# The last of eight down passes in a quantised transformer layer: other PSUM banks, another order of scaling and storing

## The chip, the cores and the metric

The kernel runs on the 8 cores of one Trainium2 chip, with no traffic between cores: core 2b + d computes half of the rows of batch b. The metric is the device time of the slowest core, in microseconds. A core has TensorE (PE), VectorE (DVE), ScalarE (ACT), GpSimd (POOL), SyncE (SP, which here only issues transfers) and 16 DMA engines.

## The reference

A layer of width 2048 on input [4, 2048, 2048], an attention part and a feed-forward part, each between two normalisations:

```python
x = x + layernorm(attention(layernorm(x), wq, wk, wv, wo))   # 32 heads of 64, 8 kv heads, rope, causal
...
Wg = (gate_w - 128) * gate_scale[:, None]      # [8192, 2048], integers 0..255
Wu = (up_w - 128) * up_scale[:, None]
Wd = (down_w - 128) * down_scale[:, None]      # [2048, 8192]
h = silu(layernorm(x) @ Wg.T) * (layernorm(x) @ Wu.T)
x = x + layernorm(h @ Wd.T)
```

The part of interest is the last: `h @ Wd.T` for the core's 1024 rows, scaled by `down_scale`, normalised over 2048 columns, added to x.

## The kernel before

**Phases.** Projections, attention and the output product take up to about 700 us. The gate and up products follow, in NGRP = 62 groups; each group forms two block results in three PSUM banks (`chain_bank`: even groups banks 0 to 2, odd groups 4 to 6) by Strassen-Winograd's seven products. ACT copies five intermediate sums out (semaphore `copied`), DVE and POOL add them (`c_dve`, `c_pool`). Then come NPASS = 8 down passes, 0 to 7; FULL = 7 is the last one's number. Units of h that don't fit are stored to the DRAM buffer `hscr` (`hs_st`) and loaded again.

**A down pass.** Pass i multiplies one quarter of the 8192 hidden entries (i // 2) with one half of the output columns (i % 2: columns 0 and 1 of four 512-wide columns in even passes, 2 and 3 in odd ones), again by seven products of half blocks. One "product" of a token tile of 128 rows is 8 matmuls of 128x128 by 512 columns. `STEPS_D = [1, 5, 6, 3, 7, 2, 4]` is the order of the seven; each runs over the four token tiles of a half, X products in banks 0 to 3, O products in banks 4 to 7. DVE reads each pair of banks (`read`, semaphore `rd`, 14 a pass, `dn` is PE's count) and adds it to the fp32 accumulator `acc` in SBUF. Between the reads DVE makes the weight sums T1 to T4 and the h sums S1 to S4, each of two SBUF blocks (`t_sum`, `s_sum`, placed by the dictionary `plan`), in time for PE's `operands`. POOL issues the loads of the next pass's weights, ACT takes off their zero point (in pass 0, DVE does: `zero_d`).

**The accumulator.** It holds 8 token tiles t by 4 columns q, `acc(c, q, t)`, 128x512 each. Columns 0 and 1 get their last addition in pass 6, columns 2 and 3 in pass 7.

**The last pass.** It goes tile by tile: for g in 0 to 3, PE does products 1, 5, (4 of tile g - 1), 6, 3, 2, 7, and at the end 2 and 4 of tile 3. Their banks come from `last_bank`: X is bank g % 2, Y is 4, Z is 6. DVE reads s1, s2, z2, y (`last_read`), ACT copies z1, s3, s4 to a stage in SBUF (`read`, `rd_act`) and POOL adds the stage to `acc` (`add`, `pool_add`), in the order `LAST_READS`. So each g finishes tiles g and g + 4.

**Scaling, normalising, storing.** Each of the 32 blocks is multiplied by `down_scale` (`dsc_b`): columns 0 and 1 by POOL (`scale`, `y_pool`), columns 2 and 3 by DVE (`scaled`, `y_dve`), in SBUF. DVE takes the statistics (`stats`, `finish`), ACT makes the factor and normalises (`final`). For the first NACC = 5 tiles of the order `TILES` POOL then issues a DMA that adds the tile to the residual already in DRAM (`accumulate`, semaphore `ac_st`). For the other three, the residual is loaded to `xr` by SP (the second and third into the place of finished tiles, after the wait for their `ac_st`), ACT adds the shift, DVE multiplies and adds (`residual`), and SP stores it.

Of the kernel before, what the change touches and what calls it, by code (L numbers as in the profile page):

```python
# [46 lines left out]
NACC = 5  # L47
# [90 lines left out]
def build_nc():  # L138
# [28 lines left out]
    with ExitStack() as top:  # L167
# [12 lines left out]
        def vf(off, cols, parts=128):  # L180
# [64 lines left out]
                c.acc.rearrange("p (u r) -> p u r", r=512)[:, 0:25:8],  # L245
                c.acc.rearrange("p (u r) -> p u r", r=512)[:, 1:26:8]]
# [125 lines left out]
def last_bank(c, g, name):  # L372
    return bank(c, {"X": g % 2, "Y": 4, "Z": 6}[name])
# [52 lines left out]
TILES = [0, 1, 4, 2, 5, 6, 7, 3]  # L426
SCALED = [0, 4, 1, 5, 2, 6, 7, 3]
# [11 lines left out]
def sp_program(c, e):  # L439
# [96 lines left out]
    for n in range(3):  # L536
# [7 lines left out]
    e.wait_ge(s.out_st, 6 * 16)  # L544
# [5 lines left out]
def pool_program(c, e):  # L550
# [156 lines left out]
    e.wait_ge(s.rd, 14 * FULL)  # L707
    for g in range(4):
        if g == 0:
            add(0)  # L710
            scale(SCALED[0])
            scale(SCALED[1])
            add(1)
        else:
            add(3 * g - 1)
            if g == 3:
                scale(SCALED[6])
            add(3 * g)
            if g < 3:
                scale(SCALED[2 * g])  # L720
            if g == 2:
                accumulate(0)
            if g == 3:
                accumulate(1)
            scale(SCALED[7 if g == 3 else 2 * g + 1])
            if g == 3:
                accumulate(2)
            add(3 * g + 1)
    accumulate(3)
    accumulate(4)  # L730
# [5 lines left out]
def pe_program(c, e):  # L736
# [299 lines left out]
    e.wait_ge(s.rd, 14 * FULL)  # L1036
    for g in range(4):
# [47 lines left out]
def act_program(c, e):  # L1085
# [227 lines left out]
    for g in range(1, 4):  # L1313
        read(3 * g - 1)
        read(3 * g)
        if g == 1:
            final(0)
# [633 lines left out]
```

## Time and profile before

| | us |
|---|---|
| median of 3 runs | 1887.34 (1886.72 to 1889.29) |
| the profiled execution's own time | 1885.9 |
| its span, core 1 (the slowest) | 1884.4 |
| spans of cores 0 to 7 | 1879.4, 1884.4, 1883.7, 1878.0, 1884.2, 1877.4, 1881.9, 1875.1 |
| PE busy, core 1 | 1776.7 (94%) |
| VectorE busy | 1203.4 (64%) |
| ScalarE busy | 1043.9 (55%) |
| GpSimd busy | 565.2 (30%) |

The profile shows one execution. Times of instructions are from the start of the core's span. A core's span is less than the execution's time by what lies around it, 1.5 us here. Matmul durations overlap, so the pace of PE is read from the length of a stretch and its count. An engine's idle time counts only where something that ends late waits for it.

### The profile page before, as it was taken

The page shows a single profiled execution, that of the slowest core. Times are in us where ns is not written, and L with a number is a line of the kernel's source. Part 1 is how long each engine was busy: PE and PEld are TensorE (multiplying, and loading weights), DVE is VectorE, ACT ScalarE, POOL GpSimd, SP SyncE. Part 2 cuts the span into 40 slices and gives each one's busy share as a digit, 9 for nine tenths or more (in the row PEclk, how much of TensorE's full clock was granted, in tenths as well). Part 3 has the DMA queues.
Part 4 walks back from the last instruction along what each step waited for, and adds up shares of the span by engine and source line. Part 5 has one row for each costly group of instructions (what it writes and reads, how often), then busy time and mean ns, then how long its engine had stood idle before and what let it go on. Part 6 is the DMA issues. An engine that isn't in the chain of part 4 may idle for free.

```text
span 1884.4 us, 28707 instructions; the slowest of 8 cores (1875.1 to 1884.4 us)
## 1 busy us (share of the span) xinstructions
PE 1776.7 (94%) x9188; PEld 872.0 (46%) x9188; DVE 1203.4 (64%) x1805; ACT 1043.9 (55%) x1201; POOL 565.2 (30%) x771
## 2 busy tenths in 40 slices
PE   4899999999989999999999999999999999999992
PEld 2345666666534444444444444444443444444440
DVE  5686788888647775555555555555556656565786
ACT  3452788888962236666666666666663333332433
POOL 1010333333330004444444444444444000000063
PEclk9899999999999999999999999999999999999996
DMA  9882323333196645555555655544447585857619
GB/s 205 197 188 57 57 46 68 68 69 68 46 160 189 190 90 110 107 107 107 109 111 112 112 112 111 105 90 85 90 82 134 90 179 90 179 89 165 149 19 205
DMA packets 135570, 214.11 MB, mean 114 GB/s; under 512 B 78049, under 2 KB 96865, under 8 KB 129409
## 3 DMA queue, kind: packets, MB, share of 16 engines
q0 software_dynamic: 33552, 126.96, 39.7%
q1 hardware_dynamic: 101874, 85.32, 16.4%
q8 instruction: 79, 1.29, 0.3%
q14 instruction: 65, 0.53, 0.1%
HBM read 286.18 MB, written 29.36 MB: 167 GB/s over the span
## 4 chain that ended last, share of the span: by engine, by line
PE 83%; DMA 7%; ACT 3%; issue 3%; DVE 2%; POOL 0%; DVEq 0%; ACTq 0%; SPq 0%; POOLq 0%
PE ps L983 40%; PE ps L1015 17%; PE ps L901 6%; PE ps L861 6%; PE ps L881 5%; PE ps L818 4%; PE ps L770 3%; DMA slab<-hscr 3%; ACT slab L1177 2%; PE ps L757 2%; DMA slab<-xb 1%; DMA slab<-out 1%; DMA slab<-wk_p 1%; DMA slab<-wv_p 1%; DMA out<-slab 1%
## 5 line engine op out<-in xcount | busy, mean ns | idle before, releaser
L983 PE MATMUL ps<-slab 128*128 128x512 bf16 x3472 | 749.9, 379 | 1.6 <-ACT slab L1232 1.6
L983 PEld LDWEIGHTS ps<-slab 128*128 128x128 bf16 x3472 | 339.5, 98 | 411.8 <-issue 2.6
L1015 PE MATMUL ps<-slab 128*128 128x512 bf16 x1792 | 391.5, 381 | 14.8 <-DVE slab L1582 4.7
L1232 ACT COPY slab<-ps 128x512 f32<-128x512 f32 x310 | 179.5, 584 | 213.6 <-PE ps L983 212.9
L1177 ACT ACTIVATE slab<-ps 128x1024 bf16<-128x1024 f32 (+1 forms) x288 | 274.5, 976 | 41.7 <-PE ps L861 37.8
L1015 PEld LDWEIGHTS ps<-slab 128*128 128x128 bf16 x1792 | 175.5, 98 | 230.8 <-issue 23.9
L1224 ACT ACTIVATE slab<-slab,qt 128x2048 bf16<-128x2048 bf16 x124 | 241.5, 1994 | 56.2 <-DMA slab<-wg_p 30.4
L1275 ACT ACTIVATE slab<-slab,qt 128x4096 bf16<-128x4096 bf16 x28 | 103.8, 3709 | 241.7 <-DMA slab<-wd_p 241.7
L596 POOL TENSOR_TENSOR slab<-slab,mask_s 128x128 bf16<-128x128 bf16 (+1 forms) x320 | 121.0, 389 | 266.7 <-ACT slab L1177 265.4
L1580 DVE TENSOR_TENSOR slab<-ps,slab 128x512 f32<-128x512 f32 x62 | 42.9, 692 | 223.2 <-PE ps L983 213.9
L861 PE MATMUL ps<-slab 65*128 65x512 bf16 (+7 forms) x768 | 165.8, 317 | 17.3 <-ACT slab L1177 16.8
L1718 DVE TENSOR_TENSOR slab<-ps,slab 128x1024 f32<-128x1024 f32 x82 | 100.3, 1223 | 105.2 <-PE ps L1015 104.8
L881 PE MATMUL ps<-slab 128*128 128x512 bf16 (+7 forms) x768 | 165.0, 316 | 1.3 <-POOL slab L596 1.2
L637 POOL TENSOR_TENSOR slab<-slab 128x512 f32<-128x512 f32 x62 | 106.9, 1724 | 170.6 <-ACT slab L1232 170.5
L818 PE MATMUL ps<-slab 128*128 128x256 bf16 x1024 | 148.8, 274 | 4.6 <-DVE qt L1379 4.6
L649 POOL DMA_DIRECT2D slab<-wd_p x64 | 34.2, 540 | 301.8 <-PE ps L1015 193.8
L640 POOL TENSOR_TENSOR slab<-slab 128x512 f32<-128x512 f32 x62 | 81.3, 1311 | 110.1 <-ACT slab L1232 110.1
L818 PEld LDWEIGHTS ps<-slab 128*128 128x128 bf16 x1024 | 94.4, 98 | 40.8 <-issue 5.8
L1487 DVE RECIPROCAL slab<-ps 64x512 f32<-64x512 f32 x32 | 107.4, 3355 | 8.2 <-PE ps L881 7.1
L901 PE MATMUL ps<-slab 128*128 128x512 bf16 x512 | 110.7, 379 | 0.0
L861 PEld LDWEIGHTS ps<-slab 65*128 65x128 bf16 x768 | 68.9, 98 | 60.2 <-issue 36.9
L881 PEld LDWEIGHTS ps<-slab 128*128 128x128 bf16 x768 | 66.3, 97 | 53.9 <-issue 3.4
(134 smaller groups left out, 1803.3 us busy)
## 6 DMA issues: line engine op xcount, KB each, us to landing
slab<-wg_p POOLq DMA_DIRECT2D x64, 512.0 KB, 8.1
slab<-wu_p POOLq DMA_DIRECT2D x64, 512.0 KB, 8.2
slab<-wd_p POOLq DMA_DIRECT2D x64, 512.0 KB, 9.3
slab<-xb SPq DMA_DIRECT2D x16, 1024.0 KB, 6.9
hscr<-slab SPq DMA_DIRECT2D x24, 512.0 KB, 10.5
slab<-hscr SPq DMA_DIRECT2D x24, 512.0 KB, 20.1
slab<-wq_p POOLq DMA_DIRECT2D x8, 1024.0 KB, 8.7
slab<-xown SPq DMA_DIRECT2D x8, 1024.0 KB, 7.4
```

Of the source, the lines that this page charges most:

```text
L596: ins = e.tensor_tensor(out=view, in0=view, in1=c.mask_s[:, None, :].broadcast_to((128, n, 64)), op=OP.mult)
L637: own.inc(e.tensor_tensor(out=cp[3], in0=cp[3], in1=cp[4], op=OP.add))
L818: ins = e.matmul(bank(c, q_bank(g, p))[:, 0:256], c.xown_t[:, dm * 1024 + p * 128:dm * 1024 + (p + 1) * 128], c.wq[g % 2][:, dm * 256:(dm ...
L861: ins = e.matmul(bank(c, 2 * (i % 2) + b)[:, off:off + n], c.kT[:, g * 2048 + cc * 128:g * 2048 + (cc + 1) * 128], c.qT[g % 2][:, at:at + ...
L881: ins = e.matmul(bank(c, 4 + ch)[:, q0 - ch * 512:q0 - ch * 512 + n], c.v[:, vcol:vcol + 128], c.p[i % PS][:, b * 512 + off:b * 512 + off ...
L901: return e.matmul(bank(c, (p * 4 + j) % 6), c.attT[:, dm * 1024 + p * 128:dm * 1024 + (p + 1) * 128], c.wo[j][:, dm * 512:(dm + 1) * 512], ...
L983: ins = e.matmul(bank(c, chain_bank(n, name)), weight(n, wn)[:, k * 128:(k + 1) * 128], tokens(tn, k), start=(k == 0 and m not in AFTER), ...
L1015: ins = e.matmul(dst, token_block(c, i // 2, an)[:, k, a * 128:(a + 1) * 128], weight_block(c, i, bn)[:, k * 512:(k + 1) * 512], start=(k ...
L1177: e.activation(out=c.p[i % PS][:, c0:c1], in_=bank(c, 2 * (i % 2), 2)[:, c0:c1], func=ACT.Exp, bias=0.0, scale=1.0).then_inc(s.exp_done, 1)
L1224: e.activation(out=w, in_=w, func=ACT.Identity, bias=c.zpv, scale=1.0).then_inc(s.w_z, 1)
L1232: e.copy(out=c.cp[n % 2][m], in_=bank(c, chain_bank(n, PRODUCTS[m][0]))).then_inc(s.copied, 1)
L1487: own.inc(e.reciprocal(out=c.rden[nr:nr + 64, 0:512], in_=bank(c, 4)[dr:dr + 64, :]))
```

## The change

In the last pass X, Y and Z products get two banks each. DVE adds columns 2 and 3 of the first four tiles in place in PSUM and scales them from there. POOL scales columns 0 and 1 from within pass 6 on, and DVE takes five of their statistics in pass 6. PE waits for less ahead of pass 0 and ahead of pass 7. Six tiles are stored by accumulating DMAs, two through the residual buffer. The diff, cut to its core:

```diff
-NACC = 5
+NACC = 6
...
         c.xr = [vf(192 * KB, 2048).rearrange("p (q r) -> p q r", q=4),
-                c.acc.rearrange("p (u r) -> p u r", r=512)[:, 0:25:8],
-                c.acc.rearrange("p (u r) -> p u r", r=512)[:, 1:26:8]]
+                c.acc.rearrange("p (u r) -> p u r", r=512)[:, 0:25:8]]
...
 def last_bank(c, g, name):
-    return bank(c, {"X": g % 2, "Y": 4, "Z": 6}[name])
+    return bank(c, {"X": (4, 5)[g % 2], "Y": (0, 2)[g % 2], "Z": (7, 1)[g % 2]}[name])
...
-TILES = [0, 1, 4, 2, 5, 6, 7, 3]
-SCALED = [0, 4, 1, 5, 2, 6, 7, 3]
+TILES = [0, 4, 1, 5, 2, 6, 3, 7]
+SECOND = [(0, 3)] + [x for g in (1, 2, 3) for x in ((g - 1, 2), (g + 3, 3), (g, 3), (g + 3, 2))] + [(3, 2), (7, 3), (7, 2)]
+SCALED = [(t, 1) for t in range(NP)] + [(t, 0) for t in range(NP)]
...
@@ sp_program @@
-    for n in range(3):
+    for n in range(NP - NACC):
         t = TILES[NACC + n]
         if n:
-            e.wait_ge(s.ac_st[n - 1], 16)
+            e.wait_ge(s.ac_st[0], 16)
...
@@ pool_program @@
-    def scale(t):
-        for q in range(2):
-            e.tensor_tensor(out=acc(c, q, t), in0=acc(c, q, t), in1=c.dsc_b[0][:, q * 512:(q + 1) * 512],
-                            op=OP.mult).then_inc(s.y_pool, 1)
+    def scale(n):
+        t, q = SCALED[n]
+        if t % 4 == 0:
+            e.wait_ge(s.rd, 14 * (FULL - 1) + 8 + 2 * (n // 4))
+        e.tensor_tensor(out=acc(c, q, t), in0=acc(c, q, t), in1=c.dsc_b[0][:, q * 512:(q + 1) * 512],
+                        op=OP.mult).then_inc(s.y_pool, 1)
...
     e.wait_ge(s.dq_in[0], 16)
-    e.wait_ge(s.rd, 14 * FULL)
...
-    accumulate(3)
-    accumulate(4)
+    for n in range(15):
+        scale(n)
+    add(0)
+    scale(15)
+    for g in range(1, 4):
+        add(3 * g - 2)
+        add(3 * g - 1)
+        if g >= 2:
+            accumulate(2 * g - 3)
+        add(3 * g)
+        accumulate(2 * g - 2)
+    add(10)
+    accumulate(5)
...
@@ pe_program @@
-    e.wait_ge(s.copied, 5 * NGRP)
-    e.wait_ge(s.c_dve, 2 * NGRP)
+    e.wait_ge(s.copied, 5 * NGRP - 5)
+    e.wait_ge(s.c_dve, 2 * NGRP - 2)
     for i in range(FULL):
         for k, name in enumerate(STEPS_D):
             operands(i, name)
+            if i == 0 and k == 1:
+                e.wait_ge(s.copied, 5 * NGRP)
+                e.wait_ge(s.c_dve, 2 * NGRP)
...
-    e.wait_ge(s.rd, 14 * FULL)
+    e.wait_ge(s.rd, 14 * FULL - 2)
     for g in range(4):
...
         operands(i, 5)
-        if g >= 1:
-            e.wait_ge(s.rd_z2, g)
+        if g == 1:
+            e.wait_ge(s.rd, 14 * FULL)
+        if g >= 2:
+            e.wait_ge(s.y_dve, SECOND.index((g - 2, 3)) + 1)
...
             operands(i, 2)
-            if g >= 1:
-                e.wait_ge(s.rd_y, g)
+            if g == 0:
+                e.wait_ge(s.rd, 14 * FULL)
+            if g == 2:
+                e.wait_ge(s.y_dve, SECOND.index((0, 2)) + 1)
...
     operands(i, 2)
-    e.wait_ge(s.rd_y, 3)
+    e.wait_ge(s.y_dve, SECOND.index((1, 2)) + 1)
...
@@ act_program @@
     read(0)
-    read(1)
     for g in range(1, 4):
+        read(3 * g - 2)
+        if g >= 2:
+            final(2 * g - 3)
         read(3 * g - 1)
         read(3 * g)
-        if g == 1:
-            final(0)
-        if g == 2:
-            final(1)
-            final(2)
-        if g == 3:
-            final(3)
-        read(3 * g + 1)
-    for n in range(4, NP):
+        final(2 * g - 2)
+    read(10)
+    for n in range(5, NP):
         final(n)
...
@@ dve_program @@
             t_sum(0, "T1")
+            s_sum(0, "S1")
             zero_d("B22")
             t_sum(0, "T2")
-            s_sum(0, "S1")
-            zero_d("B21")
     results(NGRP - 1)
...
-            plan[(0, 0, 0)] = [("S", 0, "S2")]
+            plan[(0, 0, 0)] = [("S", 0, "S2"), ("Z", 0, "B21")]
...
-    e.wait_ge(s.hs_st[11], 32)
+    plan[(FULL - 1, 5, 1)] = [("J", n, "") for n in (0, 1, 2)]
+    plan[(FULL - 1, 6, 1)] = [("J", n, "") for n in (3, 4)]
     for i in range(FULL):
+        if i == 1:
+            e.wait_ge(s.hs_st[11], 32)
...
+    def first_half(n):
+        e.wait_ge(s.y_pool, n + 1)
+        stats(*SCALED[n])
...
@@ dve_program, last_read @@
-        into = target(c, 1, block, g, 1)
-        e.tensor_tensor(out=into, in0=last_bank(c, g, x), in1=into, op=OP.add).then_inc(sem, 1)
+        into, ps = target(c, 1, block, g, 1), last_bank(c, g, x)
+        e.tensor_tensor(out=into if name in ("s1", "s2") else ps, in0=ps, in1=into, op=OP.add).then_inc(sem, 1)
...
@@ dve_program, scaled @@
+        src = acc(c, q, t)
         if t < 4:
-            e.wait_ge(s.rd_y if q == 2 else s.rd_z2, t + 1)
+            e.wait_ge(s.sum_y if q == 2 else s.sum_z2, t + 1)
+            src = last_bank(c, t, "Y" if q == 2 else "Z")
         elif t == 7 and q == 2:
-            e.wait_ge(s.rd_s4, 1)
+            e.wait_ge(s.sum_s4, 1)
+            src = last_bank(c, 3, "X")
...
-        e.tensor_tensor(out=acc(c, q, t), in0=acc(c, q, t), in1=c.dsc_b[1][:, (q - 2) * 512:(q - 1) * 512],
+        ins = e.tensor_tensor(out=acc(c, q, t), in0=src, in1=c.dsc_b[1][:, (q - 2) * 512:(q - 1) * 512],
...
@@ dve_program, the loop of the last pass, only the lines after the change @@
     for g in range(4):
         last_read(g, "s1")
         if g == 0:
             t_sum(FULL, "T3")
             t_sum(FULL, "T4")
+        else:
+            scaled(g - 1, 2)
+            scaled(g + 3, 3)
+            second_half(g - 1, 2)
+            second_half(g + 3, 3)
+            finish(g - 1)
         last_read(g, "s2")
+        if g < 3:
+            first_half(5 + g)
         last_read(g, "z2")
+        scaled(g, 3)
+        if g:
+            scaled(g + 3, 2)
+            second_half(g, 3)
+            last_read(g, "y")
+            second_half(g + 3, 2)
+            first_half(11 + g)
+            finish(g + 3)
+            if g < 3:
+                first_half(9 + g)
+        else:
+            second_half(g, 3)
+            first_half(8)
+            last_read(g, "y")
+            first_half(9)
+    first_half(15)
+    scaled(3, 2)
+    scaled(7, 3)
+    second_half(3, 2)
+    finish(3)
+    second_half(7, 3)
     last_read(3, "s4")
+    scaled(7, 2)
+    second_half(7, 2)
     finish(7)
     residual(6)
     residual(7)
```

Before, DVE's order in group g was s1, the statistics of columns 0 and 1 and the finish of tile g - 1 (from g = 2 on also the rest of tile g + 2), s2, z2, y, then scaling and statistics of columns 2 and 3 of tile g; POOL's was the group's adds with two tiles' scalings between them, `accumulate(0)` in g = 2 and `accumulate(1)` and `(2)` in g = 3.

## Rows read from the trace of the kernel before

**Rows 1.** PE in order of time, core 1: start us, us, what [idle before]

```profile
1424.70 21.75 PE L983 MATMUL ps<-slab 128*128 128x512 bf16 x100
1451.14 98.47 PE L1015 MATMUL ps<-slab 128*128 128x512 bf16 x448 [4.70 <-DVE slab L1582]
...
1747.17 48.51 PE L1015 MATMUL ps<-slab 128*128 128x512 bf16 x224 [0.99 <-DVE slab L1718]
1797.37 33.23 PE L1015 MATMUL ps<-slab 128*128 128x512 bf16 x152 [1.70 <-DVE slab L1718]
...
1845.68 7.03 PE L1015 MATMUL ps<-slab 128*128 128x512 bf16 x24 [3.42 <-DVE slab L1765]
```

**Rows 2.** The same, core 7, then core 4

```profile
1444.12 195.23 PE L1015 MATMUL ps<-slab 128*128 128x512 bf16 x896 [3.55 <-DVE slab L1582]
...
1448.06 98.34 PE L1015 MATMUL ps<-slab 128*128 128x512 bf16 x439 [5.07 <-DVE slab L1582]
```

**Rows 3.** In order of time: two weight loads of pass 0

```profile
1451.52 0.15 PEld L1015 LDWEIGHTS ps<-slab 128*128 128x128 bf16 x1 [0.28 <-issue]
...
1454.08 0.15 PEld L1015 LDWEIGHTS ps<-slab 128*128 128x128 bf16 x1 [0.28 <-issue]
```

**Rows 4.** VectorE in order of time ahead of pass 0

```profile
1436.74 2.28 DVE L1648 TENSOR_TENSOR slab<-slab 128x4096 bf16<-128x4096 bf16 x1
...
1444.03 3.35 DVE L1674 TENSOR_TENSOR slab<-slab 128x4096 bf16<-128x4096 bf16 x1
...
1447.31 2.28 DVE L1520 TENSOR_SCALAR slab<-slab 128x4096 bf16<-128x4096 bf16 x1
1449.51 0.68 DVE L1580 TENSOR_TENSOR slab<-ps,slab 128x512 f32<-128x512 f32 x1
```

**Rows 5.** Chain of work that ended last, its last part

```profile
1842.46 11.04 DMA out<-slab
...
1853.56 16.02 DMA slab<-out
```

**Rows 6.** All engines in order of time, last pass

```profile
1792.33 1.23 DVE L1718 TENSOR_TENSOR slab<-ps,slab 128x1024 f32<-128x1024 f32 x1 [2.16 <-PE ps L1015]
...
1805.45 2.07 DVE L1765 TENSOR_TENSOR slab<-ps,slab 128x512 f32<-128x512 f32 x3
...
1815.23 2.10 ACT L1303 ACTIVATE slab<-slab,nmr,rstd 128x2048 f32<-128x2048 f32 x1
...
1830.59 1.22 POOL L700 DMA_DIRECT2D out<-slab  x1
...
1847.44 1.28 DVE L1778 TENSOR_TENSOR slab<-slab 128x512 f32<-128x512 f32 x2
```

**Rows 7.** DMA queues, 1842.5 to 1884.4: packets, MB, share of engines

```profile
q0 software_dynamic: 2144, 4.19, 65.6%
q1 hardware_dynamic: 2162, 4.69, 36.3%
```

**Rows 8.** DMA queue and issue (us to landing), 1830.6 to 1839

```profile
q0 software_dynamic: 528, 1.05, 77.9%
...
out<-slab POOLq DMA_DIRECT2D x1, 1024.0 KB, 8.4
```

**Rows 9.** Groups by line, 1797 to 1885: busy us, mean ns

```profile
L691 POOL TENSOR_TENSOR slab<-slab 128x512 f32<-128x512 f32 x16 | 23.9, 1580 | 0.0
...
L1783 DVE BATCH_NORM_STATS2 qt<-slab 128x6 f32<-128x512 f32 x32 | 20.4, 679 | 0.2
L1778 DVE TENSOR_TENSOR slab<-slab 128x512 f32<-128x512 f32 x16 | 17.4, 1120 | 0.7 <-DVE slab L1765 0.7
...
L1765 DVE TENSOR_TENSOR slab<-ps,slab 128x512 f32<-128x512 f32 x17 | 11.4, 682 | 5.4 <-PE ps L1015 5.1
...
L1657 DVE TENSOR_TENSOR slab<-slab 128x4096 bf16<-128x4096 bf16 x1 | 3.4, 3354 | 0.0
```

**Rows 10.** The page's groups, whole span

```profile
L1487 DVE RECIPROCAL slab<-ps 64x512 f32<-64x512 f32 x32 | 107.4, 3355 | 8.2 <-PE ps L881 7.1
```

More of the change, by code:

```diff
@@ L530, in sp_program @@
         e.wait_ge(s.x2_st[k], 4 * 16)
-    for n in range(3):
+    for n in range(NP - NACC):
         t = TILES[NACC + n]
         if n:
-            e.wait_ge(s.ac_st[n - 1], 16)
+            e.wait_ge(s.ac_st[0], 16)
         e.dma_start(out=c.xr[n], in_=c.out[t * 128:(t + 1) * 128, :].rearrange("p (q r) -> p q r", q=4)).then_inc(s.xr_in[n], 16)
-    for n in range(3):
+    for n in range(NP - NACC):
         t = TILES[NACC + n]
@@ L543, in sp_program @@
         e.wait_ge(s.ac_st[n], 16 if TILES[n] < 4 else 32)
[L544 removed]
+    e.wait_ge(s.out_st, 4 * 16)
 def pool_program(c, e):
@@ L706, in pool_program @@
     e.wait_ge(s.dq_in[0], 16)
-    e.wait_ge(s.rd, 14 * FULL)
[L708 to L715, printed above, removed]
-            if g == 3:
[L717 to L720, printed above, removed]
-            if g == 2:
[L722 to L728, printed above, removed]
-    accumulate(3)
-    accumulate(4)
+    for n in range(15):
[11 more added lines that the diff above has]
+    accumulate(5)
 def pe_program(c, e):
@@ L1719, in read, with stats @@
         ins.then_inc(s.rd, 1)
+    def stats(t, q):
+        own.inc(e.bn_stats(out=c.ystat[:, t * 24 + q * 6:t * 24 + q * 6 + 6], in_=acc(c, q, t)))
+    def first_half(n):
+        e.wait_ge(s.y_pool, n + 1)
+        stats(*SCALED[n])
     plan = {}
@@ L1750, in dve_program @@
                 for what, x, name in plan.get((i, k, p), []):
-                    (s_sum if what == "S" else t_sum)(x, name)
+                    if what == "S":
+                        s_sum(x, name)
+                    elif what == "T":
+                        t_sum(x, name)
+                    elif what == "Z":
+                        zero_d(name)
+                    else:
+                        first_half(x)
     def last_read(g, name):
         x, done, block, sem = {"s1": ("X", s.l1, "C11", s.rd_s1), "s2": ("X", s.l6, "C12", s.rd_s2),
-                               "z2": ("Z", s.l3_, "C12", s.rd_z2), "y": ("Y", s.l2, "C11", s.rd_y),
-                               "s4": ("X", s.l4, "C21", s.rd_s4)}[name]
+                               "z2": ("Z", s.l3_, "C12", s.sum_z2), "y": ("Y", s.l2, "C11", s.sum_y),
+                               "s4": ("X", s.l4, "C21", s.sum_s4)}[name]
         e.wait_ge(done, g + 1)
@@ L1763, in last_read, with second_half @@
             e.wait_ge(s.rd_s1, g + 1)
-        into = target(c, 1, block, g, 1)
-        e.tensor_tensor(out=into, in0=last_bank(c, g, x), in1=into, op=OP.add).then_inc(sem, 1)
-    scaled_so_far = []
+        into, ps = target(c, 1, block, g, 1), last_bank(c, g, x)
+        e.tensor_tensor(out=into if name in ("s1", "s2") else ps, in0=ps, in1=into, op=OP.add).then_inc(sem, 1)
     def scaled(t, q):
+        src = acc(c, q, t)
         if t < 4:
-            e.wait_ge(s.rd_y if q == 2 else s.rd_z2, t + 1)
+            e.wait_ge(s.sum_y if q == 2 else s.sum_z2, t + 1)
+            src = last_bank(c, t, "Y" if q == 2 else "Z")
         elif t == 7 and q == 2:
-            e.wait_ge(s.rd_s4, 1)
+            e.wait_ge(s.sum_s4, 1)
+            src = last_bank(c, 3, "X")
         else:
             e.wait_ge(s.pool_add, LAST_READS.index((t - 4, "s4" if q == 2 else "s3")) + 1)
-        e.wait_ge(s.dq_in[1], 16)
-        e.tensor_tensor(out=acc(c, q, t), in0=acc(c, q, t), in1=c.dsc_b[1][:, (q - 2) * 512:(q - 1) * 512],
-                        op=OP.mult).then_inc(s.y_dve, 1)
-        scaled_so_far.append((t, q))
-    def stats(t, q):
-        own.inc(e.bn_stats(out=c.ystat[:, t * 24 + q * 6:t * 24 + q * 6 + 6], in_=acc(c, q, t)))
-    def early(t):
-        e.wait_ge(s.y_pool, 2 * SCALED.index(t) + 2)
-        for q in range(2):
-            stats(t, q)
-    def late(t, qs=(2, 3)):
-        for q in qs:
-            scaled(t, q)
-        for q in qs:
-            e.wait_ge(s.y_dve, scaled_so_far.index((t, q)) + 1)
-            stats(t, q)
+        if (t, q) == SECOND[0]:
+            e.wait_ge(s.dq_in[1], 16)
+        ins = e.tensor_tensor(out=acc(c, q, t), in0=src, in1=c.dsc_b[1][:, (q - 2) * 512:(q - 1) * 512],
+                              op=OP.mult)
+        ins.then_inc(s.y_dve, 1)
+    def second_half(t, q):
+        e.wait_ge(s.y_dve, SECOND.index((t, q)) + 1)
+        stats(t, q)
     def finish(t):
```

36 lines of the change are left out of this document (3 added, 33 removed).

## The prediction

> **What bounds the kernel now.** I read the core's PE instructions in order of time first, because the edit touches only the seam between two phases and the last of eight passes. PE runs on at 48.51 us for 224 matmuls (28 products of eight), 1.73 us a product [rows 1]. The places where it stops are few: 4.70 us before the first down pass, 1.70 us before the last one, and 3.42 us near the end of that one. On other cores the first stop is 3.55 and 5.07 us [rows 2]; core 4, with the longer, and core 1 are the slow ones (1884.2 and 1884.4 us against core 7's 1875.1). After the 4.70 us stop PE came back at half its rate: eight weight loads stand 0.43 us apart instead of 0.216 [rows 3], the rate of the lower of its two clock levels (1.2 GHz), and it cost 1.63 us more. On core 7, which stopped for 3.55 us, 896 matmuls follow in 195.23 us [rows 2], full pace from the first on.
>
> Then I read what PE waited for at the seam. VectorE, not the products, was late: after the last product of the gate/up phase (1446.45, the end of the first of [rows 1]) it still had a zero point and two results to do [rows 4].
>
> Last I read the end. PE's last matmul ends at about 1854, yet the span ends at 1884.4. The chain of waits there goes through an accumulating store, a 16.02 us residual load of the third residual tile and its store [rows 5]. The reader should see in the DMA rows of 1842.5 to 1884.4 that both queues' packets together took 101.9% of the 16 engines' time there [rows 7]: from 1842.46 on the tail is a heap of transfers, not a latency. Tile 0 was normalised at 1817.3, but POOL issued its accumulating store only at 1830.59 [rows 6]: POOL stood behind its adds and sixteen scalings.
>
> **The head: the first product waits for group 60 only, the sums are reordered.** Product 1 of pass 0 writes banks 0 to 3; group 61 holds 4 to 6. So PE may go on at 1446.5. It waits again before product 5, 4 x 1.73 = 6.9 us later, at 1453.4. VectorE must by then have done sum T1, S1, the zero point of B22, T2 and the two results. From 1436.7 (T1's start in the timeline) with 2.28 for T1 and T2, 3.35 for S1, 1.2 to 2.3 for the zero point and 0.6 for each result [rows 4], the results end at 1447.7 to 1449.5, at least 3.9 us before they are needed. If that cover were gone, each us later is a us of PE. The zero point of B21, moved into pass 0, takes 2.28 behind S2 and is needed only by T4 and product 2, over 20 us on. The wait for the last h store, moved to pass 1, frees VectorE's first read, but PE did not wait for that. The two stores, the weight loads of POOL and all later loads are issued on the same counters of PE and so move with it. Gain: 4.70 + 1.63 = 6.3 us on this core, taken whole, since every later pass keeps its waits; other cores gain 3.3 to 7. The bounds are 4.7 (the clock falls anyway, later) and 6.7 (with the small gap at the issue).
>
> **The seam into the last pass.** PE no longer waits 1.70 us for the last read of pass 6, as its first two products go to banks 4 and 7. What is late next is VectorE. Before, the second read of bank X of tile 0 ended at about 1806.1 [rows 6], just when PE came to product 7. Now VectorE has five statistics more before that (0.62 apiece, 3.1 us) where it idled 2.16 us ahead of the last pair's read [rows 6]. And POOL now scales from the end of pass 6's reads on, beside T1, T2, T3 and T4. Such a sum of two SBUF blocks takes 2.28 alone [rows 4] and 3.35 with POOL busy [rows 9]: 1.07 us for each of up to four. The order of ends, with half of that in each: read 1794.3, T2 1797.2, read 1798.4, two statistics 1799.6, s1 1800.3, T3 1803.1, T4 1806.0, s2 1806.9. Product 7 of tile 0 starts at 1804.5 with no contention and 1808.4 with all of it; I take 1807.1, since POOL's instructions leave gaps. It started at 1806.2 before, so the 1.70 us saved are spent again, and 0.9 more.
>
> Rule and row side by side: beside the same busy POOL, scalings with two SBUF operands took 1.12 us on average and sums with a PSUM operand 0.68 [rows 9]; undisturbed, two scalings took 1.28 together, 0.64 each [rows 6]. The Trainium skill (VectorE: DVE Perf Modes, The TRN2 errata) gives a PSUM source 120 cycles of fixed cost against 58 for SBUF at 0.96 GHz, which speaks against keeping sums in PSUM. By that rule alone the nine scalings that now read PSUM would lose 0.6 us in all, an estimate; by the rows they gain 4.0.
>
> **Inside the last pass.** VectorE's sixteen scalings took 17.4 us [rows 9]: nine now read PSUM (0.68), seven stay (1.12): 14.0, a gain of 3.4 to 4.0. Five of 32 statistics move out: 3.1. In-place sums into PSUM have no row. Their bounds are nothing extra (0.68, the nearest: same operands, other target) and the longest VectorE row on 512 columns of PSUM, a reciprocal of 3.36 [rows 10]; I take 0.68. A middle group then needs four sums 2.7, four scalings 3.6, seven statistics 4.3, two finishes 1.3, dependency gaps 0.3: 12.2 us, against PE's seven products, 12.1. VectorE keeps up, with one to two us of slack at each of PE's waits for s1 and s2, so I cost further stalls at 0 (bound 3). From product 7 of tile 0 there are 23 products, 39.8 us: PE ends at 1847.0 where it ended at 1854.
>
> **POOL and the stores.** All these are times before the head's shift. POOL has 15 of 16 scalings behind it by about 1805. Tile 0: its chain ends with product 2 (before product 7), column scaling and finish on VectorE at 1815.9, normalised by ACT at 1819.4 (1.3 us of small steps and 2.10, [rows 6]), store issued 1819.6 instead of 1830.6. It lands 8.4 us later [rows 8], at 1828.0. Only then is the second residual load issued; the first residual tile loads long before. Tile 4's store waits for ACT and POOL's adds and goes at 1829.0. From there the load of the second residual tile, five accumulating stores and two plain stores remain. Before, from 1842.46 to 1884.4, it was 4 accumulating stores, 1.5 loads and 3 stores in 41.9 us. By [rows 7] an accumulating tile costs 65.6% of 41.9 us for 4.19 MB, 6.9 us per tile of 1.05 MB, a plain one 36.3% for 4.69 MB, 3.4 us. One more of the first, half a load and one store fewer: +6.9 - 1.6 - 3.4 = +1.9, so 43.7 us: 1829.0 + 43.7 = 1872.7. Are the engines never idle? Arrivals by the order of ACT and POOL: 1831.7, 1841, 1843.8, 1850 to 1852, plain stores from 1856; work handed in keeps them busy to 1845.7 when the 1841 one comes, and so on. The last tile's own chain (finish about 1854.7, residual sum to 1860, store of 3 to 6) ends by 1866, so it is hidden under the heap. If a gap of 3 opens, the end moves by 3.
>
> **The sum.** Span 1884.4; tail 1884.4 - 1872.7 = 11.7; head 6.3; together 18.0: span 1866.4. This execution took 1885.9, 1.5 over its span: 1867.9; the median of the runs is 1.4 above that execution: 1869.3. I say 1869.
>
> **The rivals.**
> *Only the head pays* (11%): the accumulating stores come no sooner, since VectorE falls behind in each group (its load equals PE's) or ACT's copies wait on POOL's adds; the sum of the transfers is nearly the same, so the end does not move. For it: 12.2 against 12.1. Against: the 13 us in which tile 0 lay finished. Time 1887.3 - 6.3 = 1881; with half the tail gain 1875.
> *The transfers run faster once spread* (10%): the engines were only full because all was due at once and neighbours loaded the same memory; one accumulating store alone showed 77.9% of 8.4 us, 6.6 us of work [rows 8]. Then the end is PE's chain: 1847.0 plus 9 for the last finish and residual, plus 6 for a store: 1862, less 6.3: span 1855.7, time 1859.
> *Slower* (6%): the sums in place. Nine of them (z2 and y of four tiles, s4 of the last) stand on VectorE's path. Each us more costs about nine; with 3 us of slack and 18 us to lose, it decides at 0.68 + 21/9 = 3.0 us a sum. At 3.36, 9 x 2.68 = 24 - 3 = 21 more: 1890. For it: no row of VectorE writes PSUM. Against: all 512-column rows with a PSUM operand and a plain add are 0.68.
> *Nothing* (4%): gain at the head and a loss of the same size behind it, 1885 to 1889.
> *As forecast* (69%): 1863 to 1876.
>
> **How the numbers follow.** A difference under about 0.2% (3.8 us) can't be told from none in this kernel. My forecast, the head alone and the fast case lie beyond it: faster 0.90, same 0.04, slower 0.06. The likeliest case's range comes from the unknowns: product 7 at 1804.5 to 1808.4 (-2.6, +1.3), stalls 0 to 3, head -0.4 to +1.6, transfers +-4 (an estimate: twice the 8.4 less 6.6 us by which a store alone outlasts its work). To leave out no more than 2 in 10 it goes to 1860 and 1880.
>
> **What would show it.** Head: PE's stop before line 1015's first matmul gone, full clock there. Seam: PE starts the last pass without a stop, then waits about 2 us for s1 and s2 of tile 0, and T2 to T4 at 3.3 us. In-place sums: rows of 0.68 with a PSUM target. Scalings from PSUM 0.68. PE's stop of 3.42 gone. First accumulating store about 11 us nearer the pass's start, DMA near 100% for 44 us up to the end. The forecast fails if the DMA share shows holes between stores, if the in-place sums cost over 2 us, or if ACT is late with its finals so that the first stores come after 1825 less the shift.

## The result, and the profile after

| | before | after |
|---|---|---|
| median | 1887.24 us | 1871.9 us |
| profiled execution | 1885.9 us | 1872.51 us |
| its span (slowest core, core 1 in both) | 1884.4 us | 1871.0 us |
| spans of cores 0 to 7 | see before | 1856.5, 1871.0, 1859.2, 1869.9, 1859.1, 1864.9, 1868.9, 1857.6 us |

The ratio is 0.9912 (95% interval 0.9883 to 0.9942), 16 to 17 us less; forecast were 18. Some executions of any kernel here are some per cent longer, with a lower granted clock on the cores of a die (one of these four, at 2128.1 us; without it the median is 1871.3), and they are left out of all medians and differences below, while the ratios of e1 to e4 still count two of the kernel before (1907 and 1911 us) and that of e2 four of its own (1900 to 1906).

**PE in order of time, core 1** (answers to [rows 1]: start, length, what, [idle before]), then core 2 (answers to [rows 2]):

```profile
1442.77 96.86 PE L1008 MATMUL ps<-slab 128*128 128x512 bf16 x448
1541.93 98.54 PE L1008 MATMUL ps<-slab 128*128 128x512 bf16 x448 [2.31 <-DVE slab L1712]
...
1739.19 51.96 PE L1008 MATMUL ps<-slab 128*128 128x512 bf16 x240 [1.26 <-DVE slab L1714]
1791.52 5.34 PE L1008 MATMUL ps<-slab 128*128 128x512 bf16 x24 [0.36 <-DVE slab L1780]
1798.39 39.87 PE L1008 MATMUL ps<-slab 128*128 128x512 bf16 x184 [1.54 <-DVE slab L1780]
```

```profile
1441.42 193.55 PE L1008 MATMUL ps<-slab 128*128 128x512 bf16 x896
```

Pass 0 follows the gate/up phase with no stop. On core 2, 896 matmuls (four passes) run in 193.55 us, and on core 1 half as many in 96.86: that is full pace. The last pass starts inside the stretch from 1739.19, so the stop of 1.70 us is gone; 0.36 and 1.54 us come back at products 6 and 7 of its first tile. Behind them 23 products run unbroken (39.87 us), and the stop of 3.42 us is gone. PE ends at 1838.3. Pass 6 began at 1747.17 before and begins at 1739.19 now, 8.0 us earlier: that is the shift by which times of the last pass are compared below. Not all of it is the change's (see the account of the head).

**All engines in order of time, last pass, core 1** (answers to [rows 6]):

```profile
1791.29 3.08 DVE L1651 TENSOR_TENSOR slab<-slab 128x4096 bf16<-128x4096 bf16 x1
...
1794.30 3.35 DVE L1654 TENSOR_TENSOR slab<-slab 128x4096 bf16<-128x4096 bf16 x1
...
1798.77 0.68 DVE L1780 TENSOR_TENSOR ps<-ps,slab 128x512 f32<-128x512 f32 x1
1799.62 0.69 DVE L1795 TENSOR_TENSOR slab<-ps,slab 128x512 f32<-128x512 f32 x1 [0.17 <-DVE ps L1780]
...
1803.99 0.68 DVE L1795 TENSOR_TENSOR slab<-slab 128x512 f32<-128x512 f32 x1
...
1807.66 2.10 ACT L1304 ACTIVATE slab<-slab,nmr,rstd 128x2048 f32<-128x2048 f32 x1
...
1810.43 1.24 POOL L704 DMA_DIRECT2D out<-slab  x1 [2.78 <-ACT slab L1304]
...
1819.62 1.32 POOL L704 DMA_DIRECT2D out<-slab  x1
```

The first two rows are T3 and T4 of the last pass; the third is a sum left in PSUM, the next two are scalings from PSUM and from SBUF. ACT has normalised tile 0 at 1809.8 and POOL issues its store at 1810.43, 0.7 us later and 20.2 before the 1830.59 of the kernel before, 12.2 when the shift is taken off; then the pair that follows at 1819.62.

**Groups by line, 1785 to 1871** (answers to [rows 9]: busy us, mean ns | idle before):

```profile
L695 POOL TENSOR_TENSOR slab<-slab 128x512 f32<-128x512 f32 x7 | 12.8, 1855 | 0.1
...
L1780 DVE TENSOR_TENSOR ps<-ps,slab 128x512 f32<-128x512 f32 x9 | 6.2, 687 | 2.1 <-PE ps L1008 2.1
L1795 DVE TENSOR_TENSOR slab<-ps,slab 128x512 f32<-128x512 f32 x9 | 6.2, 686 | 0.6 <-DVE ps L1780 0.2
...
L1795 DVE TENSOR_TENSOR slab<-slab 128x512 f32<-128x512 f32 x7 | 4.8, 685 | 1.9 <-POOL slab L688 1.9
```

All sixteen scalings take 0.69 us on average, whatever their source.

**DMA queues from the second accumulating store to the end** (answers to [rows 7]: packets, MB, share of 16 engines), then the same time in four stretches (us; PE, PEld, DVE, ACT, POOL busy; granted clock, DMA share, GB/s):

```profile
q0 software_dynamic: 2763, 5.36, 66.5%
q1 hardware_dynamic: 1360, 3.15, 20.3%
```

```profile
1819.60:1850.00 30.40, 18.66 (x87) 8.22 (x85) 25.12 (x45) 19.10 (x29) 15.49 (x14) 0.89 1.02 163
1850.00:1861.50 11.50, 0.00 (x0) 0.00 (x0) 1.40 (x3) 0.00 (x0) 0.00 (x0) 0.50 1.08 277
1861.50:1867.40 5.90, 0.00 (x0) 0.00 (x0) 0.00 (x0) 0.00 (x0) 0.00 (x0) 0.50 0.23 65
1867.40:1871.00 3.60, 0.00 (x0) 0.00 (x0) 0.00 (x0) 0.00 (x0) 0.00 (x0) 0.50 0.00 0
```

The queues' work is 86.8% of 51.4 us, 44.6 us of all engines, as forecast (43.7 at 101.9% is 44.5). But it doesn't fill the time. The engines are full to 1861.5; then follow 5.9 us at 23% and 3.6 us at nothing. The GB/s of the 5.9 us in 40 slices shows what is left there, and a stretch within it has the share:

```profile
GB/s 250 250 278 222 111 194 139 139 111 139 139 97 97 28 28 28 42 56 14 14 14 14 14 14 14 14 14 14 14 14 14 0 14 14 14 14 0 0 0 0
```

```profile
1864.00:1867.00 3.00, 0.00 (x0) 0.00 (x0) 0.00 (x0) 0.00 (x0) 0.00 (x0) 0.50 0.07 14
```

14 GB/s is one packet of 2 KB in a slice of 0.15 us, and a share of 0.07 is about one engine of 16: one engine still works off its packets of accumulating stores, one after another, while the others have done. From the last full slice to the last packet it takes 5.0 us on cores 1 and 3, 3.7 on core 6 and 0.9 to 1.7 on the others; in the kernel before it took 2.0 to 3.4.

**What SP's queue waited for at the end, before and after** (us in total, times, longest), core 1, and then core 0 after:

```profile
SPq L167 <- PEq L167: 0.2, 1, 0.2
```

```profile
SPq L167 <- PEq L167: 3.6, 1, 3.6
```

```profile
SPq L546 <- DMA out<-slab: 2.8, 1, 2.8
SPq L167 <- PEq L167: 0.8, 1, 0.8
```

L167 is the wait in which the program ends. It lasts 0.2 us on all eight cores before and 0.8 to 3.6 us after. L545 waits for the accumulating stores and L546, behind it, for the plain ones. Where both L546 and L167 stand, they add up to 3.6 us on each of the cores: the program ends 3.6 us behind the last accumulating store's landing, and a plain store that lands within that time costs nothing more. Counted from the last DMA packet, the end comes 4.2 us later on all eight cores of e3 below, where accumulating stores land last, and 0.6 to 1.1 us later in the kernel before and in the kernels where plain stores do.

### The profile page after: what moved, and what is told of

It is laid out like the page before. It is cut to its first block, busy times and chain, and to the rows that moved or that the text cites. A ratio compares the mean times of both kernels' runs of the same rounds, so it can differ in the third digit from the quotient of the medians.

```text
span 1871.0 us, 28698 instructions; the slowest of 8 cores (1856.5 to 1871.0 us)
## 1 busy us (share of the span) xinstructions
PE 1772.6 (95%) x9188; PEld 871.0 (47%) x9188; DVE 1201.0 (64%) x1802; ACT 1044.7 (56%) x1201; POOL 570.1 (30%) x773
## 4 chain that ended last, share of the span: by engine, by line
PE 84%; DMA 6%; ACT 3%; issue 3%; DVE 3%; POOL 0%; DVEq 0%; ACTq 0%; SPq 0%; POOLq 0%
PE ps L976 40%; PE ps L1008 17%; PE ps L894 6%; PE ps L854 6%; PE ps L874 5%; PE ps L811 4%; PE ps L763 3%; DMA slab<-hscr 3%; ACT slab L1178 2%; PE ps L750 2%; DMA slab<-xb 1%; DMA slab<-wk_p 1%; DMA slab<-wv_p 1%; PE ps L921 0%; PE ps L772 0%
```

## The experiments

Kernels of one job ran on one chip beside the kernel before, and across jobs they are compared by how far they lie below it (the last column):

| | us | ratio (95% interval) | kernel before | us less |
|---|---|---|---|---|
| the change | 1871.3 | 0.9912 (0.9883 to 0.9942) | 1887.2 | 15.9 |
| e1 head alone | 1881.9 | 0.9952 (0.9926 to 0.9979) | 1888.5 | 6.6 |
| e2 change without head | 1879.6 | 1.0015 (0.9966 to 1.0063) | 1888.5 | 8.9 |
| e3 late stores | 1884.3 | 0.9970 (0.9949 to 0.9991) | 1888.5 | 4.2 |
| e4 five accumulating stores | 1869.9 | 0.9891 (0.9858 to 0.9923) | 1888.5 | 18.6 |
| e5 the change again | 1875.4 | 0.9923 (0.9910 to 0.9937) | 1889.2 | 13.8 |
| e6 e4, statistics later | 1870.0 | 0.9897 (0.9882 to 0.9912) | 1889.2 | 19.2 |
| e7 sums in SBUF | 1873.6 | 0.9914 (0.9902 to 0.9926) | 1889.2 | 15.6 |
| e8 one store left out | 1864.0 | 0.9865 (0.9852 to 0.9879) | 1889.2 | 25.2 |
| e9 head and early stores | 1871.3 | 0.9917 (0.9902 to 0.9933) | 1887.1 | 15.8 |
| e10 wait at the seam | 1873.1 | 0.9926 (0.9913 to 0.9938) | 1887.1 | 14.0 |
| e11 e4 again | 1866.2 | 0.9890 (0.9875 to 0.9905) | 1887.1 | 20.9 |
| e12 e4, half a load early | 1863.5 | 0.9878 (0.9864 to 0.9891) | 1887.1 | 23.5 |

The ratios of e1, e3 and e4 lie up to 0.0013 low by the executions that they count, and e2's lies high. Differences below are taken from the last column. The change itself lies 13.8 to 15.9 us below, so 2 us is what two such rows can't tell apart.

**e1: the head alone**, in the kernel before.

```diff
-    e.wait_ge(s.copied, 5 * NGRP)
-    e.wait_ge(s.c_dve, 2 * NGRP)
+    e.wait_ge(s.copied, 5 * NGRP - 5)
+    e.wait_ge(s.c_dve, 2 * NGRP - 2)
...
+            if i == 0 and k == 1:
+                e.wait_ge(s.copied, 5 * NGRP)
+                e.wait_ge(s.c_dve, 2 * NGRP)
```

with the new order of VectorE's sums ahead of pass 0.

> The kernel before with the head of the change alone: the first product waits for group 60 only, S1 ahead of the zero point of B22, the zero point of B21 in pass 0, the wait for the last h store in pass 1. Theory A (the head pays 4.7 us of idle plus 1.6 of slow clock, and all of it reaches the end, since everything after it hangs on PE): 5 to 7 us less than before, about 1881. Rival (the head's gain is given back in the middle, where loads of h hold up the even passes on some cores): 0 to 3 less, 1884 to 1887. In the profile of A the stop ahead of the first down product is gone on every core and pass 0 runs at full pace.

Measured: 6.6 us less. PE's timeline, core 6, still has the stops of the last pass:

```profile
1444.53 96.86 PE L1015 MATMUL ps<-slab 128*128 128x512 bf16 x439
...
1793.04 33.23 PE L1015 MATMUL ps<-slab 128*128 128x512 bf16 x149 [1.70 <-DVE slab L1721]
...
1841.35 3.73 PE L1015 MATMUL ps<-slab 128*128 128x512 bf16 x10 [3.44 <-DVE slab L1774]
```

That lies within the 5 to 7 us expected. The head is worth what it was forecast to be, and the rest of the gain comes from elsewhere.

**e2: the changed kernel without the head**, the same edit reversed.

> The changed kernel with the head put back as it was before. Theory A: 5 to 7 us more than the changed kernel, about 1877 to 1878, so that the rest alone is worth 9 to 10 against before. Rival (the two parts are not independent; the tail's DMA work or the end cost decides): under 3 more than the changed kernel.

Measured: four executions count, at 1878.84, 1879.51, 1879.64 and 1883.96 us; their median is 8.9 less than the kernel before and 5 to 7 worse than the change, in line with e1. Four of twelve are few, and the interval of the ratio would allow no difference at all, so e1 carries the reading.

**e3: the changed kernel with its stores issued as late as before.**

```diff
-        if g >= 2:
-            accumulate(2 * g - 3)
+        if g == 3:
+            accumulate(1)
         add(3 * g)
-        accumulate(2 * g - 2)
+        if g >= 2:
+            accumulate(2 * g - 4)
     add(10)
+    accumulate(3)
+    accumulate(4)
     accumulate(5)
```

> The changed kernel with POOL issuing the accumulating stores as late as the kernel before did (the first after the second add of group 2, two in group 3, three at the end); the six stores, sums, scalings and PE's order stay. Theory A (the tail is a heap of transfers that starts with the stores): the first store goes about 12 us later, the heap of 45 us can start only then, and the kernel is 7 to 10 us slower than the changed one, 1878 to 1881. Rival B (the tail's gain comes from PE and VectorE finishing earlier, through the PSUM sums and the missing stops): within 2 us of the changed kernel, with PE ending at the same place.

Measured: 4.2 us less than before, 10 to 12 worse than the change, where 7 to 10 were expected. PE's stretches and stops in the last pass are those of the changed kernel to 0.02 us; the end wait L167 is 3.6 us on all eight cores. Core 2, the slowest, issues its first and second store at:

```profile
1824.36 1.23 POOL L704 DMA_DIRECT2D out<-slab  x1
...
1835.04 1.32 POOL L704 DMA_DIRECT2D out<-slab  x1
```

So nearly all that the last pass gives goes through the time at which POOL issues its stores. PE's saved stops, with late stores, leave the kernel 2.4 us behind the head alone. The second store still comes 3.1 us earlier than on e1's slowest core, but from there to the end it is 47.8 us against 42.2; e3 has one accumulating store more than e1, so it is not PE's part alone.

**e4 and e11: the changed kernel with five accumulating stores**, the order otherwise kept; tile 6 goes through a residual buffer and a plain store too, as tiles 3 and 7 do.

```diff
-NACC = 6
+NACC = 5
...
-            e.wait_ge(s.ac_st[0], 16)
+            e.wait_ge(s.ac_st[2 * n - 2], 16)
...
     add(10)
-    accumulate(5)
...
+    residual(5)
```

> The changed kernel with five accumulating stores as before and three tiles through the residual buffers (tiles 6, 3, 7; the third residual loads into tile 1's place). The work of the 16 DMA engines is nearly the same (6.9 us each way). Theory A with the new end term (in the trace of the changed kernel the last instruction comes 3.6 us after the last accumulating transfer, and only 0.2 us after the last plain one): the accumulating stores now end well before the plain ones, so the end cost falls from 3.6 to about 0.2 to 1 on the late cores, 2 to 4 us less than the changed kernel: 1867 to 1869. Rival C (that end wait is chance, or belongs to the length of the kernel): same as the changed kernel within 1.5 us and the end wait stays 3 to 4.

> Five accumulating stores again, for a tighter comparison with the changed kernel and the two beside it: 2 to 5 us below the changed kernel (0.987 to 0.990 of the kernel before), end wait 0.2 us on every core.

Measured: 18.6 and 20.9 us less than before. Core 1 of e4 from its second accumulating store to the end, in three stretches (its end wait is 0.2 us, as on every core of e4 and e11):

```profile
1821.89:1850.00 28.11, 18.64 (x87) 8.18 (x85) 23.10 (x42) 16.07 (x24) 13.21 (x12) 0.88 1.02 167
1850.00:1863.00 13.00, 0.00 (x0) 0.00 (x0) 5.94 (x8) 2.99 (x5) 0.00 (x0) 0.50 0.98 305
1863.00:1866.70 3.70, 0.00 (x0) 0.00 (x0) 0.00 (x0) 0.00 (x0) 0.00 (x0) 0.50 0.60 226
```

The stretch is 44.8 us in place of 51.4, and the last 3.7 us run at 60% and 226 GB/s. The sixth accumulating store costs about as much engine time as the load and the plain store that it replaces (6.9 against twice 3.4 us), yet 3 to 7 us at the end: 18.6 against 15.9 of the change, 19.2 (e6) against 13.8 (e5) on one chip, 20.9 against 14.0 (e10) on another. The last of these is more than the 2 to 5 us expected.

**e5: the changed kernel again**, to stand beside e6 to e8.

> The changed kernel itself, unedited, beside the three that follow, so that differences of 2 us can be read on one chip. 1870 to 1873; the end wait after the last accumulating transfer is 3.6 us on at least the late cores.

Measured: 13.8 us less than before.

**e6: five accumulating stores, and the five statistics out of pass 6.**

```diff
-    plan[(FULL - 1, 5, 1)] = [("J", n, "") for n in (0, 1, 2)]
-    plan[(FULL - 1, 6, 1)] = [("J", n, "") for n in (3, 4)]
...
             first_half(9)
+            first_half(0)
+            first_half(4)
+        if 1 <= g <= 3:
+            first_half(g)
```

> The changed kernel with five accumulating stores and three residual tiles as in the run before, and the five statistics that the change put into pass 6 moved behind the reads of the last pass instead, into VectorE's idle places there (two in group 0, one each in groups 1 to 3). Theory A (the stores' heap starts with PE's and VectorE's chain of tile 0, so PE's two stops of 0.36 and 1.54 us there reach the end): PE's stops shrink by 1 to 1.9 us, the first store goes that much earlier, and the kernel is 3 to 5 us faster than the changed one run beside it, of which 2 to 3 are the end wait. Rival (VectorE has no room in the groups and the stops only move): as fast as five accumulating stores alone, 2 us below the changed one, or slower.

Measured: 19.2 us less. PE's two stops of 0.36 and 1.54 us shrink to one of 0.83, but the first store comes 23.3 us behind the pass's start in place of 22.7 (core 1 of both), and the time is that of e4 and e11 within what two rows can't tell apart. What VectorE saves at the seam it owes tile 0 later. That the early statistics hold PE up at a cost isn't borne out.

**e7: sums of columns 2 and 3 into SBUF, scaled from there**, with the new banks kept.

```diff
-        e.tensor_tensor(out=into if name in ("s1", "s2") else ps, in0=ps, in1=into, op=OP.add).then_inc(sem, 1)
+        e.tensor_tensor(out=into, in0=ps, in1=into, op=OP.add).then_inc(sem, 1)
```

> The changed kernel with the z2, y and s4 sums written to the accumulator in SBUF and scaled from there; banks, waits and order stay. Theory A (VectorE keeps up with PE with 1 to 2 us of slack in every group; a scaling from SBUF costs 0.44 us more only while POOL adds): at most 1.5 us slower than the changed kernel, scalings of 0.65 to 1.1. Rival B (the sums in PSUM are what made the last pass shorter): 4 us slower or more, with PE's stop ahead of product 7 of tile 3 back.

Measured: 15.6 us less, as the changed kernel. The scalings have a median of 0.68 us, but two pairs stood beside POOL's adds; on core 7 one pair took 2.38 us and the other:

```profile
1839.29 4.96 DVE L1793 TENSOR_TENSOR slab<-slab 128x512 f32<-128x512 f32 x2
```

The sixteen together took 15.4 us against 11.0 in the changed kernel. So keeping the sums in PSUM does spare VectorE 4.4 us (forecast were 3.4 to 4.0), and the end doesn't feel it, at least with six accumulating stores.

**e8: tile 2's accumulating store left out.** The DMA of this tile is never issued, so the result lacks the feed-forward part of its rows.

```diff
-        accumulate(2 * g - 2)
+        if g < 3:
+            accumulate(2 * g - 2)
```

> The changed kernel without the accumulating store of tile 2 (its rows keep the residual alone), one of six; all compute stays. Theory A (the tail is bound by the 16 DMA engines' work): 6.9 us of work less, 5 to 7 us faster than the changed kernel. Rival (each store has its own latency and the last one decides): within 1.5 us, since the last accumulating store is issued at the same place.

Measured: 11.4 us below e5, where 5 to 7 were expected. The work of one tile is 6.9 us, and the end wait is 0.2 us on every core here, as plain stores land last, against 3.2 to 3.5 on the late cores of e5. Together they make 10 of the 11.4 us, so the engines' work does reach the end; the two parts were not measured apart.

**e9: the kernel before, with the head and with POOL's stores in the new place.** Nothing else: old banks, sums in SBUF, five accumulating stores.

```diff
             if g < 3:
                 scale(SCALED[2 * g])
-            if g == 2:
-                accumulate(0)
-            if g == 3:
-                accumulate(1)
             scale(SCALED[7 if g == 3 else 2 * g + 1])
-            if g == 3:
-                accumulate(2)
+            accumulate((None, 0, 1, 3)[g])
             add(3 * g + 1)
-    accumulate(3)
+            if g == 2:
+                accumulate(2)
     accumulate(4)
```

> The kernel before with the head of the change and, in the last pass, only POOL's order changed: its five accumulating stores are issued as soon as their tiles are normalised (the first behind group 1's scalings, the next two in group 2, the fourth in group 3), with the old banks, sums in SBUF, scalings and PE waits. Theory A (the tail is a heap of DMA work whose start counts): the first store about 10 us earlier than in the kernel before, 7 to 9 us off on top of the head's 6.3: 1873 to 1876, so all but 1 to 4 us of the change. Rival B (the new banks, the scaling ahead and the unblocked product made it): within 3 us of the head alone, 1879 to 1882.

Measured: 15.8 us less, from three executions, as fast as the whole change and 2 us below the 1873 to 1876 expected. Core 5, PE's last stretch, POOL's first two stores, and the DMA share:

```profile
1841.89 8.13 PE L1011 MATMUL ps<-slab 128*128 128x512 bf16 x24 [7.61 <-DVE slab L1770]
```

```profile
1813.30 1.20 POOL L700 DMA_DIRECT2D out<-slab  x1
...
1825.96 1.25 POOL L700 DMA_DIRECT2D out<-slab  x1
```

```profile
1850.00:1860.00 10.00, 0.03 (x1) 0.00 (x0) 9.52 (x16) 5.48 (x9) 2.25 (x2) 0.72 0.72 106
1860.00:1869.80 9.80, 0.00 (x0) 0.00 (x0) 6.04 (x9) 2.98 (x5) 0.00 (x0) 0.50 0.84 321
```

Its first store comes 13.0 us before that of e1's slowest core, at 1826.25, while PE stops for 7.61 us, more than in the kernel before (3.42). The DMA engines have a hole at 1850 to 1860 (72%), while VectorE is still busy with the last tiles.

**e10: the changed kernel, whose first product of the last pass waits for the last read again.**

```diff
-    e.wait_ge(s.rd, 14 * FULL - 2)
+    e.wait_ge(s.rd, 14 * FULL)
```

> The changed kernel with PE's old wait for all of pass 6's reads ahead of the first product of the last pass. The prediction had it that this wait's 1.70 us are only spent at VectorE's s1 and s2 afterwards: the same time as the changed kernel within 1 us, with PE's stop at the seam about 2 us and the stops behind it 0.36 and 1.54 us smaller by as much. Rival (the unblocked products are a gain of their own): 1.5 to 2 us slower.

Measured: 14.0 us less, as the changed kernel. Core 5:

```profile
1791.10 8.79 PE L1008 MATMUL ps<-slab 128*128 128x512 bf16 x40 [2.27 <-DVE slab L1714]
1800.77 39.87 PE L1008 MATMUL ps<-slab 128*128 128x512 bf16 x184 [0.87 <-DVE slab L1780]
```

The stop of 2.27 us at the seam takes the place of the later ones: 3.14 us in all for 1.90. The end doesn't move by more than the measurement can tell.

**e12: five accumulating stores, and half of the second residual tile loaded early** into 4 KB a partition that stand empty by then; the other loads are made in halves.

```diff
+        c.xrh = [[x[:, 2 * hf:2 * hf + 2] for hf in range(2)] for x in c.xr]
+        c.xrh[1][0] = vf(156 * KB, 1024).rearrange("p (q r) -> p q r", q=2)
...
+            for hf, m in ((0, 0), (1, 0), (0, 1)):
```

> Five accumulating stores, with columns 0 and 1 of the second residual tile loaded ahead of the heap, into 4 KB a partition that nothing uses in the down passes; loads go as half tiles. Theory A (the end is the heap's start plus its work): 1.7 us of work leave the heap, so 1 to 2 us below five accumulating stores. Rival (the last store's own chain decides by now): no difference.

Measured: 2.6 us below e11 on the same chip (expected were 1 to 2), and 23.5 below the kernel before. It beats both kernels. Half a megabyte at 3.4 us a tile is 1.7 us of work taken out of the heap of transfers; the rest is within what two kernels differ by from run to run.

## Why the prediction held, and where it missed

Direction, size and range were right: 1871.9 us in 1860 to 1880, with the likeliest case in 1863 to 1876. That the sum came so close is in part luck, as two errors of opposite sign stand in it (below).

**The head.** Forecast 6.3 us, measured 6.6 (e1). The mechanism is in the trace: the stop of 4.70 us is gone and pass 0 runs at full pace. That this core's pass 6 begins 8.0 us earlier and not 6.3 is chance for the most part. Its gate/up phase ended 3.7 us earlier than before (1442.8 against 1446.45), while over the cores those ends lie at 1440.6 to 1446.5 before and 1440.8 to 1445.7 after. Then 2.0 us were lost again up to pass 6, of which 1.7 by the lower clock behind the stop of 2.31 us. One reading was wrong: I took core 7's 195.23 us for 896 matmuls [rows 2] for full pace. Full pace is 193.55 us, as core 2 now shows. So core 7 too had run at the lower clock (its granted clock at 1446 to 1448 is 0.50, 1.2 GHz) after its stop of 3.55 us, and lost 1.68 us by it; each core gained its stop and this. The sum for core 1 was not touched by it.

**The seam.** Forecast: the 1.70 us saved come back as two waits of about 2 us, product 7 of tile 0 at 1807.1. With the shift of 8.0 us that is 1799.1; it started at 1798.39, with stops of 1.90 us in all. T2 to T4 took 2.96, 3.08 and 3.35 us beside POOL, near the 3.3 of the forecast. By e10 the unblocking is worth nothing, at least with six accumulating stores.

The Trainium skill (SBUF — State Buffer, Who interferes with whom) says that a VectorE instruction with two SBUF inputs contends with a GpSimd instruction that reads SBUF, and one with at most one SBUF input does not, and the trace agrees: a sum of two SBUF blocks took 2.28 us alone and 3.35 beside POOL, while a sum with one operand in PSUM stayed at 0.68. By the other rule of the Trainium skill that I weighed (VectorE: DVE Perf Modes, The TRN2 errata) PSUM should cost more; at 512 columns the rows give 0.686 us from PSUM and 0.685 from SBUF, and the measurement decides.

**Inside the pass.** In-place sums in PSUM: 0.69 us, as taken; the slower rival (3.0 us and more) is out. Scalings from PSUM 0.69, as forecast; those that stay in SBUF 0.685 and not 1.12, 3.0 us of VectorE less than forecast, and some of it spent in waits for POOL's adds (1.9 us). That POOL's pauses are the reason is likely, but no run separates it. VectorE is busy for 10.69 of 12.80 us in the stretch from 1819.60, so it keeps up with less strain than my 12.2 against 12.1. PE ended at 1838.3 where 1847.0 less 8.0 was forecast, 1839.0. For the kernel before I had PE end at about 1854; its last stretch [rows 1] ends at 1852.7. No term of the sum hangs on that.

**The stores.** First and second accumulating store at 1819.6 and 1829.0, less 8.0: 1811.6 and 1821.0; measured 1810.43 and 1819.62, 1.2 and 1.4 early. 0.7 of it is product 7 that began early; the rest fits the cheaper scalings.

**The term that was mis-sized** is the 43.7 us "from there". Its work was right to 0.1 us. What I added to the time of its start was this work at the pace and with the end of the kernel before; the heap took 51.4 us on core 1 and 45.2 to 50.3 on the others. Core 1 of the kernel before, and of the changed kernel:

```profile
1842.46:1881.20 38.74, 7.03 (x24) 2.69 (x24) 24.63 (x41) 13.59 (x22) 10.63 (x10) 0.65 1.08 222
1881.20:1884.40 3.20, 0.00 (x0) 0.00 (x0) 0.00 (x0) 0.00 (x0) 0.00 (x0) 0.50 0.26 102
```

```profile
1819.60:1861.50 41.90, 18.66 (x87) 8.22 (x85) 26.52 (x46) 19.10 (x29) 15.49 (x14) 0.78 1.04 195
```

Behind the full part come 3.2 us before and 9.5 after: 6.3 us of the 7.7 by which the term was short. The end wait is 3.4 of them (3.6 us behind an accumulating store, 0.2 where plain stores are last, as before, so that [rows 7] didn't hold it). The other 2.9 are the late DMA engine. The last 1.4 fit the lower share in the full part, 1.04 against 1.08. Why one engine is late stays open, and that an accumulating store is last doesn't bring it about by itself: in e3 it is so on all cores, and they need only 1.0 to 3.0 us from the last full slice to the last packet. In e4 and e11 the end wait goes, and 3 to 7 us with it. Against the forecast span of 1866.4 the sum reads: 7.7 more for the heap, 1.4 less for the stores, 1.7 less because this core began pass 6 8.0 us earlier and not 6.3: 1871.0.

**The rivals.** Only the head pays (1881) is refuted by e1: 6.6 of 15.9 us. Transfers that run faster once spread (1859): refuted, the work was the same to 0.1 us. Slower by the in-place sums: refuted. Nothing: refuted.

**Where the gain comes from, and what is open.** The head gives 6.6 us and the early stores alone another 9 (e9 against e1; 10 to 12 by e3 against the change). The rest of the change adds nothing to that (e9 and the changed kernel are the same), but not because each part is idle: on the same chip e9 and e11 differ by 5.1 us, at five accumulating stores each. The traces put this into the start of the heap. On e11's slowest core the second store goes at

```profile
1821.10 1.32 POOL L705 DMA_DIRECT2D out<-slab  x1
```

4.9 us before e9's 1825.96, and from there to the end it is 43.3 us against 43.8. So banks and order together are worth about 5 us when they are let through, and the sixth accumulating store takes them away. The early statistics (e6) don't show them by themselves. The sums in PSUM (e7) and the unblocked product (e10) were only tried with the sixth store in place, which would have hidden them. So what holds the 5 us, the banks or the new order on VectorE and POOL, was not separated. Why one DMA engine is late was not tried either.

## What to carry to other kernels

Where the DMA share is full up to the end, the time is the start of the last backlog plus its work: issue the stores as early as their data stand, and count the DMA engines' work before the compute engines' time. Then look at what lands last; here the end came 3.6 us behind the landing of an accumulating store, and 0.2 us behind that of a plain one. Time saved on a compute engine counts only where the transfers start earlier by it; here 4.4 us of VectorE moved nothing (e7).

## What the runs showed of the hardware

- The end wait: 3.6 us from the landing of the last accumulating store to the last instruction (all cores of e3; in the changed kernel L546 and L167 together), 0.2 us where plain stores land last (all cores of the kernel before, e4, e6, e8, e9).
- An accumulating store costs twice a plain one in engine time: 6.9 against 3.4 us of 16 engines per 1.05 MB ([rows 7]; after, 66.5% of 51.4 us for 5.36 MB is 6.7).
- The clock came back at its lower level (granted clock 0.50, 1.2 GHz) after the shorter stops too: ahead of pass 0 of the kernel before after 3.55 us on core 7 (195.23 us for 896 matmuls against 193.55), and in the changed kernel after core 1's 2.31 us ahead of pass 2 (98.54 us for 448 against 96.85). But it did not after 2.79 us on core 2 of the kernel before, so the length of the stop alone doesn't tell (439 of 448 matmuls are in the record there):

```profile
1551.37 96.85 PE L1015 MATMUL ps<-slab 128*128 128x512 bf16 x439 [2.79 <-DVE slab L1716]
```

- A VectorE operation on two SBUF blocks of 512 columns can take up to 2.5 us beside a busy POOL where it takes 0.68 alone (e7, a pair in 4.96 us); the seventeen with a PSUM operand took 0.67 to 0.69 there.
